# Five engines' loops over the expert tiles written out with constants

### What does this kernel compute?

```python
# x = x + attention(layernorm(x))           16 heads of 8, causal
def ffn(t):                                 # t = layernorm(x)
    probs = softmax(t @ Wr + br)            # 16 experts
    topv, topi = top_k(probs, 2)
    gate = sum(one_hot(topi) * topv)
    h = relu(t @ W1[e] + b1[e])             # 128 -> 512, for each expert e
    y = h @ W2[e] + b2[e]                   # 512 -> 128
    return sum_e gate[e] * y[e]
x = x + ffn(layernorm(x))
```

### Which lines change?

The five loops of four tiles become Python loops, so the program holds every tile's instructions with constants: the wait values, the table positions and the loop turns no longer go through a register. The table reads and the splitting of the word into four experts stay, and so does the order of the instructions.

```diff
--- before.py
+++ after.py
@@ -518,7 +518,7 @@
             sp.wait_ge(s_pad, held(sp, 16 * (E + 1)))
             for t in range(XG):
                 sp.dma_start(xg[t][:, :], routed[bass.ds(start[t], P), :]).then_inc(s_g[t], 16)
-            with sp.Fori(XG, TILES, XG) as t:
+            for t in range(XG, TILES, XG):
                 for q in range(XG):
                     at = first_row(t + q)
                     sp.wait_ge(s_gt, held(sp, t + (q - XG + 1)))
@@ -646,7 +646,7 @@
                 pool.wait_ge(s_yg, held(pool, t + 1))
                 pool.indirect_dma_start(results[:, :], bass.IndirectOffsetOnAxis(ap=ydest[q][:, 0:1], axis=0), yg[q % 2][:, :], None,
                                         bounds_check=2 * B * T - 1, oob_is_err=False).then_inc(s_ys[q % 2], 16)
-            with pool.Fori(0, TILES, XG) as t:
+            for t in range(0, TILES, XG):
                 for q in range(XG):
                     store(t + q, q)
 
@@ -788,7 +788,7 @@
                 rows_T(t + 2, (t + 2) % XG)
                 tile(t + 1, (t + 1) % XG)
                 gate(t, t)
-            with act.Fori(XG, TILES - XG, XG) as t:
+            for t in range(XG, TILES - XG, XG):
                 for q in range(XG):
                     rows_T(t + (q + 2), (q + 2) % XG)
                     tile(t + (q + 1), (q + 1) % XG)
@@ -998,7 +998,7 @@
                 turn_rows(t + 2, (t + 2) % XG)
                 first(t + 1, (t + 1) % XG)
                 second(t, t, e[t])
-            with pe.Fori(XG, TILES - XG, XG) as t:
+            for t in range(XG, TILES - XG, XG):
                 for q in range(XG):
                     turn_rows(t + (q + 2), (q + 2) % XG)
                     first(t + (q + 1), (q + 1) % XG)
@@ -1270,7 +1270,7 @@
                 bias(t, t)
                 last_columns(t + 2, (t + 2) % XG)
                 weights(t + 3, (t + 3) % XG, e[t])
-            with dve.Fori(XG, TILES - XG, XG) as t:
+            for t in range(XG, TILES - XG, XG):
                 for q in range(XG):
                     act_half(t + (q + 1), (q + 1) % XG)
                     bias(t + q, q)
```

### What does the profiler show before the change?

One profiled execution on the slowest core, in us unless ns is written; L12 is line 12 of the kernel. 1 busy time (PEld: TensorE's weight loads), 2 busy tenths in 40 slices (PEclk: granted clock), 3 DMA queues, 4 the chain that ended last, 5 costly groups with the idle time before them and its releaser, 6 DMA issues.

```text
span 636.9 us, 15725 instructions
## 1 busy us (share of the span) xinstructions
PE 508.8 (80%) x4293; PEld 345.0 (54%) x4326; DVE 450.0 (71%) x1450; ACT 378.9 (59%) x915; POOL 352.8 (55%) x529
## 2 busy tenths in 40 slices
PE   2158999999898998998999987320999999999930
PEld 0024555455454454454554542210899999999920
DVE  4438868879779779688698771544477777677736
ACT  4405876886877877877867777110455555555510
POOL 7203444655865956948748758435144455444543
PEclk9999999999999999999999999555799999999975
DMA  2343444344343343443775004634122222222138
GB/s 81 99 115 95 126 118 106 113 99 128 93 130 104 109 122 94 119 109 102 210 217 182 18 11 128 224 109 110 43 61 60 66 61 69 57 62 63 50 119 277
DMA packets 61939, 67.86 MB, mean 107 GB/s; under 512 B 8402, under 2 KB 52245, under 8 KB 59456
## 3 DMA queue, kind: packets, MB, share of 16 engines
q1 hardware_dynamic: 56128, 58.22, 32.6%
q0 software_dynamic: 4608, 8.47, 4.1%
q10 hardware_dynamic: 1152, 0.53, 0.4%
HBM read 44.63 MB, written 21.12 MB: 103 GB/s over the span
## 4 chain that ended last, share of the span: by engine, by line
PE 40%; DVE 19%; POOL 12%; issue 12%; DMA 9%; ACT 4%; DVEq 2%; SPq 1%; POOLq 0%; ACTq 0%
PE pU L862 7%; PE pO L832 6%; PE pU L980 5%; PE pS L848 5%; DMA result_rows<-yg,ydest 5%; PE pS L990 5%; POOL routed_rows L633 4%; POOL pr L590 3%; DVE nmax L1051 3%; PE pM L823 3%; PE pM L910 2%; PE pU L866 2%; POOL rstd L600 2%; DVE nmax L1053 2%; PE pM L914 1%
## 5 line engine op out<-in xcount | busy, mean ns | idle before, releaser
L691 ACT ACTIVATE pr<-pS 128x512 f32<-128x512 f32 (+1 forms) x352 | 185.0, 556 | 61.8 <-PE pS L848 59.4
L862 PE MATMUL pU<-ks,qs 96*128 96x512 bf16 (+3 forms) x512 | 116.1, 308 | 27.0 <-DMA ks<-k_parts 17.3
L647 POOL DMA_INDIRECT result_rows<-yg,ydest x80 | 78.9, 987 | 93.2 <-ACT yg L781 79.4
L590 POOL TENSOR_SCALAR_AFFINE_SELECT pr<-pr 128x512 f32<-128x512 f32 x128 | 81.0, 638 | 58.9 <-ACT pr L691 55.2
L848 PE MATMUL pS<-qs,ks 128*128 128x256 bf16 (+3 forms) x480 | 102.0, 294 | 8.8 <-ACT pr L691 8.4
L1051 DVE TENSOR_REDUCE nmax<-pU 128x2 f32<-128x1024 f32 x64 | 78.1, 1220 | 37.4 <-PE pU L866 25.1
L862 PEld LDWEIGHTS pU<-ks,qs 96*128 96x128 bf16 x512 | 45.4, 99 | 86.4 <-DVE nmax L1051 21.6
L832 PE MATMUL pO<-pr,va 128*9 128x512 f32 (+3 forms) x1024 | 87.1, 434 | 6.1 <-POOL pr L590 1.7
L633 POOL DMA_INDIRECT routed_rows<-rows,dest x64 | 64.6, 1010 | 46.8 <-DVE res_row L1172 30.3
L990 PE MATMUL pS<-qs,xnT 128*128 x640 | 85.9, 278 | 0.1
L866 PE MATMUL pU<-maskneg,identb 128*128 128x256 bf16 (+1 forms) x320 | 82.3, 257 | 0.0
(11 more groups left out here) (168 smaller groups left out, 849.4 us busy)
## 6 DMA issues: line engine op xcount, KB each, us to landing
ks<-k_parts SPq DMA_DIRECT2D x48, 192.0 KB
qs<-q_parts SPq DMA_DIRECT2D x16, 384.0 KB
xg<-routed_rows SPq DMA_DIRECT2D x80, 65.0 KB, 1.8
w1s<-L_ffn_W SPq DMA_DIRECT2D x4, 1024.0 KB, 7.3
ks<-result_rows SPq DMA_DIRECT2D x8, 512.0 KB, 6.8
q_parts<-parts SPq DMA_DIRECT2D x16, 192.0 KB, 2.8
k_parts<-parts SPq DMA_DIRECT2D x16, 192.0 KB, 2.8
qs<-q_parts SPq DMA_DIRECT2D x16, 192.0 KB
```

The source lines that it names most:

```text
L590: pool.affine_select(out=diag, in_=diag, compare_op=ALU.is_ge, fill=0.0, base=0, pattern=[[0, G], [1, P]], channel_multiplier=-1).then_inc ...
L647: pool.indirect_dma_start(results[:, :], bass.IndirectOffsetOnAxis(ap=ydest[q][:, 0:1], axis=0), yg[q % 2][:, :], None, bounds_check=2 * B ...
L691: act.activation(prob_of[kb][:, h:h + nh, :], pS[:, (g + i) % 2, 0:nh * QN[kb]].rearrange("p (h q) -> p h q", h=nh), ACT.Exp, scale=SCALE) ...
L862: pe.matmul(dst, qs[0:MROW, p1, h, qt * P:(qt + 1) * P], ks[0:MROW, p1, h, 0:(qt + 1) * P], start=start, stop=False, skip_group_check=True)
```

### How fast was the old version?

| What | Value |
|---|---|
| median of three runs | 639.4 us (639.15 to 641.1) |
| the profiled execution, its time and its span | 638.7 us, 636.9 us |
| granted TensorE clock, mean | 0.939 |
| busy share: TensorE, its weight loads, VectorE, ScalarE, GpSimd | 80%, 54%, 71%, 59%, 55% |
| 480 to 600 us (expert stage), TensorE busy in each 40 us | 39.80, 39.03, 39.83 us |
| the same, VectorE | 31.22, 29.92, 31.14 us |
| instruction queues q8 and q14 | 26 packets, 0.43 MB; 25 packets, 0.20 MB |
| row tile of the expert stage, issue to landing, median | 1.8 us |

### What did the forecast say?

The prediction took TensorE to set the pace in the expert stage, with 18 stops of 0.25 us, at best 4.4 us, behind a late VectorE; it took 4.0 us as gain, so 635.4 us, range 632.5 to 640.5.

### Faster or slower?

The kernel now needs 0.98% more time.

The kernel with all five loops written out takes 645.73 us against 639.27 us, a ratio of 1.0098 (95% interval 1.0073 to 1.0124): 6.5 us slower. The profiled executions lie further apart, with spans of 646.9 and 636.9 us. Of these 10.0 us, 7.9 lie between the first and the last transpose of the expert stage (445.8 to 604.8 us before, 447.7 to 614.6 us after), and 1.9 ahead of it. The granted clock is 1.00 from 480 to 600 us in both.

The account below looks back on a forecast made before the run.

Parts of the forecast that it names:

- TensorE sets the pace and stops 0.25 us once in four tiles, because VectorE is late: Expert stage: TensorE idles about 0.25 us, 18 times, 4.4 us in all, when VectorE reads the expert word.
- If VectorE's 0.24 us at the table read is the address, constants take it away: VectorE's queue at the table read: without address arithmetic, VectorE comes about 0.25 to 0.35 us earlier, as much as TensorE waits.
- VectorE's wait for result stores should shrink, and is not on the path: VectorE's 7.0 us behind result stores should shrink since GpSimd loses its loop turns; claimed not on the path.
- The sum: a gain of 4.0 us and no other term: Expert stage: at best 18 x 0.25 = 4.4 us gained, taken as 4.0, giving 635.4 us.
- Longer code could stop TensorE; straight code ahead of the stage speaks against it: Strongest slower case: five code fetches stopping TensorE 1.8 us each, 9 us against 4 gained, 644.4 us; slower 0.17.

### Why was the prediction wrong?

The main cause of the 6.5 us is the fetching of TensorE's own longer code in the expert stage. TensorE alone written out takes 645.7 us against 638.45 us; all but TensorE written out takes 637.1 us. TensorE does not wait for that code. A 16 KB packet of it comes about once in 12 us and often holds back one of the sixteen shares of a result store (once 2.27 us behind the other fifteen); ScalarE stands for its result buffer, and the copy that TensorE's next transpose needs is queued behind. With four result buffers instead of two, and eight for row numbers and gates instead of four, the same code takes 630.62 us, with as many packets and TensorE busy for 40.00 us of each 40. That the length of the code does it, and not the constants, is shown in the main: TensorE's loop kept, but in one turn of 72 tiles, took 643.91 us against 639.41 us.

- **TensorE sets the pace and stops 0.25 us once in four tiles, because VectorE is late.** This held. VectorE alone written out brought these stops from 4.4 to 1.2 us and the time from 638.45 to 635.88 us (ratio 0.9971).
- **If VectorE's 0.24 us at the table read is the address, constants take it away.** This missed. The address was one register operation of 57 ns; the 0.24 us was the visible part of the read itself, 0.30 us, which stays, as do the 190 ns of splitting. With VectorE alone written out its gap ahead of the copy of the next weights fell from 0.87 us to about 0.7 us, in the single cases of the timeline 0.67 and 0.74. Most of the stops ended all the same; which of the other register operations gave the rest is not shown.
- **VectorE's wait for result stores should shrink, and is not on the path.** The first half missed, and the second looked at one engine only. With all five written out it doubled from 7.0 to 14.0 us; with all but TensorE it was 5.8. ScalarE's wait for the same stores, which the prediction did not look at, was 16.6 us before and 35.8 after (450 to 600 us), and TensorE stood behind it. Whether VectorE's own wait cost anything is not shown.
- **The sum: a gain of 4.0 us and no other term.** This is the failed step: the fetching of the longer code was put at nothing. It cost 7.2 us with TensorE alone written out. The gain was put too high too, though its bound of 4.4 us was read rightly (18 stops of 0.244 us): it was 2.6 us with VectorE alone, 1.35 with all but TensorE. ScalarE's wait for stores was 20.0 us with VectorE alone, and only with deeper buffers were the matmuls without a stop from 480 to 600 us.
- **Longer code could stop TensorE; straight code ahead of the stage speaks against it.** The price given to this case, 644.4 us, was near the 645.73 measured, but by luck: five stops of 1.8 us were assumed, a number that no row gave, from TensorE missing its instructions, and the runs show some ten packets in 120 us that delay stores. The argument that TensorE runs at nine tenths in straight code ahead asked only whether TensorE gets its instructions. It does, as the run with deeper buffers shows. It did not ask whose transfers the fetches delay and how many buffers stand behind those, and so slower was held to be unlikely.

In the Trainium skill, "Runtime: NRT & Kernel Launch", section "Instruction fetch mechanics", code comes in 16 KiB blocks over a DMA queue, the next one while the present one runs, and the cost is "mostly hidden". The packets of 16384 bytes on q8 agree, and for TensorE itself so does its 40.00 us of 40; for the kernel the measurement decides, and it was not hidden. That section of the Trainium skill also says that kernels prefer full unrolling where possible; here it cost 6.5 us.

What stays open: 1.9 us of the profiled difference lie ahead of the expert stage, where the first transpose came between 445.2 and 447.7 us over all the runs, whether or not code was written out. And the code of the other four engines, whose packets are 8 KB, may cost something: 637.1 us with four engines written out and 635.88 us with VectorE alone, but their intervals overlap. Open too is what held the late share ahead of the code packet's recorded start, and why TensorE with constants lost 7.2 us where the length of its code alone lost 4.5.

### What carries over to other kernels?

When a loop is written out, look in the DMA queues of its stretch for instruction packets: none before and some after means new traffic beside the data. If a store or load with few buffers paces the stage, write out only the engine whose register work is late (here VectorE, 2.6 us gained), or first deepen the ring of buffers that are filled and stored in turn (with all written out, 7.8 us gained). A ring whose engines already wait for it (ScalarE 16.6 us here) can be the next limit when anything else gets faster: do not call it off the path without looking at what waits behind it.

### What did the runs show of the hardware?

Instruction fetches stand in the trace as DMA packets like others: 16384 bytes on q8 for TensorE, 8192 on q14 with the other engines written out, taking 0.9 to 1.6 us and 0.3 to 0.7 us in the expert stage. While all five engines ran loops of four tiles, none came between 480 and 600 us. One of them at the wrong moment makes a transfer of sixteen shares as late as its slowest: 4.54 us, where the median store took 2.3. TensorE was not starved by them: with deeper result buffers it was busy for 40.00 us of each 40 from 480 to 600 us while eleven came for it.
